# Half the clears of the spare tile, one-hots from 16-bit columns in the order (column, edge), and ranks by 13 products

## The edit

The clear of the spare tile is done behind every second gather or scatter, and the counts that are waited for are halved. The one-hots of the edge stages become [edge, node, tile] in place of [edge, tile, node]: both operands and the result are bf16, and the innermost run is that of the 8 tiles, for which a column tile of 128 x 128 x 8 bf16 is filled once per stage (in PSUM for tent and spline, by 8 transposes). The products and transposes on TensorE read a one-hot with a stride of 8 elements, and ScalarE's widening copies turn the order back. The spline stage makes its one-hot in bf16 and ScalarE widens it. The node numbers are kept in bf16 (`lo_s`, `lo_d`); turn and first sum copy them ahead of the one-hot. In the place stage the ranks come from 13 products a group, whose moving operand is repeated by a stride of zero, in place of 44, and the total becomes the ninth of the ranks.

```diff
     def begin(self, pool):
-        pool.sem_inc(self.cleared, T)
+        pool.sem_inc(self.cleared, T // 2)
...
-            pool.wait_ge(self.cleared, g * T + (t + T // 2))
+            pool.wait_ge(self.cleared, g * (T // 2) + (t + T // 2) // 2)
...
     def clear(self, pool, t):
-        pool.memset(self.of[:, t, :], 0.0).then_inc(self.cleared, 1)
+        if t % 2 == 1:
+            pool.memset(self.of[:, t, :], 0.0).then_inc(self.cleared, 1)
...
-def one_hot(k, dve, out, lo, column=None):
-    return dve.tensor_tensor(out, mid(k.column[:] if column is None else column, T), last(lo, LO), ALU.is_equal)
+def columns(k, ph):
+    return sb(k, ph, "column16", [LO, LO, T], BF16)
+
+
+def fill_columns(k, dve, c, column16):
+    c.after(dve.tensor_copy(column16[:], last(k.column[:], T)))
+
+
+class PsumColumns:
...
+        self.rows = sb(k, ph, "rows", [LO, T, LO], BF16)
+        self.of = pb(k, ph, "column16", [LO, LO, T], BF16)
...
+    def turn(self, pe):
+        flat = self.of[:].rearrange("p l t -> p (l t)")
+        pe.wait_ge(self.rowed, 1)
+        for j in range(T):
+            m = self.k.nc.tensor.transpose(flat[:, j * LO:(j + 1) * LO], self.rows[:, j, :], self.k.ident16[:])
+        m.then_inc(self.columned, 1)
+
+
+def one_hot(dve, out, column16, lo):
+    return dve.tensor_tensor(out, column16, mid(lo, LO), ALU.is_equal)
...
-                        for t in range(T):
-                            to = rank_p[b][0:P, t // 4, (t % 4) * 2 * KEYS:(t % 4 + 1) * 2 * KEYS]
-                            nc.tensor.matmul(to, before16[:], one[:, t, :], start=True, stop=t == 0)
-                            for u in range(t):
-                                nc.tensor.matmul(to, k.ones16[:], one[:, u, :], start=False, stop=u == t - 1)
-                        for u in range(T):
-                            m = nc.tensor.matmul(total_p[b][:, 0:2 * KEYS], k.ones16[:], one[:, u, :],
-                                                 start=u == 0, stop=u == T - 1)
+                        nc.tensor.matmul(upon(0, 0, 4), before16[:], one[:, 0:4, :], start=True, stop=False)
+                        for u in range(3):
+                            nc.tensor.matmul(upon(0, u + 1, 3 - u), k.ones16[:], mid(one[:, u, :], 3 - u), start=False, stop=u == 2)
+                        nc.tensor.matmul(upon(1, 4, 5), k.ones16[:], mid(one[:, 0, :], 5), start=True, stop=False)
+                        nc.tensor.matmul(upon(1, 4, 4), before16[:], one[:, 4:8, :], start=False, stop=False)
+                        for u in range(1, T):
+                            first = max(4, u + 1)
+                            m = nc.tensor.matmul(upon(1, first, T + 1 - first), k.ones16[:], mid(one[:, u, :], T + 1 - first),
+                                                 start=False, stop=u == T - 1)
...
-        hot_d = [sb(k, ph, "hot_d", [LO, T, LO], BF16) for _ in range(8)]
+        hot_d = [sb(k, ph, "hot_d", [LO, LO, T], BF16) for _ in range(8)]
...
-                    m = nc.tensor.transpose(turned_p[:, t, :], hot_d[b % 8][:, t, :], k.ident16[:])
+                    m = nc.tensor.transpose(turned_p[:, t, :], hot_d[b % 8][:, :, t], k.ident16[:])
...
-                        nc.scalar.copy(hot_s[b][:], hot16[b][:]).then_inc(widened, 1)
+                        nc.scalar.copy(hot_s[b][:], hot16[b][:].rearrange("p l t -> p t l")).then_inc(widened, 1)
...
-                        one_hot(k, dve, hot_s[b2][:], k.head_s[:, tiles(g), SLO], column_p).then_inc(hot, 1)
+                        one_hot(dve, hot16[b2][:], column.of[:], k.lo_s[:, tiles(g)]).then_inc(hot, 1)
...
+                        act.wait_ge(hot, g + 1)
+                        nc.scalar.copy(hot_s[b % 2][:], hot16[b % 2][:].rearrange("p l t -> p t l")).then_inc(widened, 1)
```

More of the change, by code:

```diff
@@ L220, in at_block, with __init__, begin @@
     return ap[:, bass.ds(v, 1), :].rearrange("p a f -> p (a f)")
-def one_hot(k, dve, out, lo, column=None):
-    return dve.tensor_tensor(out, mid(k.column[:] if column is None else column, T), last(lo, LO), ALU.is_equal)
+def columns(k, ph):
[3 more added lines that the diff above has]
+class PsumColumns:
+    def __init__(self, k, ph):
+        self.k = k
+        self.rows = sb(k, ph, "rows", [LO, T, LO], BF16)
+        self.of = pb(k, ph, "column16", [LO, LO, T], BF16)
+        self.rowed, self.columned = ph.sems("rowed", "columned")
+    def begin(self, dve):
+        for j in range(T):
+            m = dve.tensor_scalar(self.rows[:, j, :], self.k.ones16[:], self.k.eighth[:], float(j * (LO // T)), ALU.mult, ALU.add)
+        m.then_inc(self.rowed, 1)
+        dve.wait_ge(self.columned, 1)
+    def turn(self, pe):
+        flat = self.of[:].rearrange("p l t -> p (l t)")
+        pe.wait_ge(self.rowed, 1)
+        for j in range(T):
+            m = self.k.nc.tensor.transpose(flat[:, j * LO:(j + 1) * LO], self.rows[:, j, :], self.k.ident16[:])
+        m.then_inc(self.columned, 1)
+def one_hot(dve, out, column16, lo):
+    return dve.tensor_tensor(out, column16, mid(lo, LO), ALU.is_equal)
 def constants_phase(k, weights, x):
@@ L233, in constants_phase @@
     k.lane = sb(k, None, "lane", [LO, 1])
+    k.eighth = sb(k, None, "eighth", [LO, 1])
     k.ident = sb(k, None, "ident", [LO, LO])
@@ L274, in _ @@
                 dve.wait_ge(made, 3)
-                dve.tensor_copy(k.lane[:], lane_i[:])
+                c.after(dve.tensor_copy(k.lane[:], lane_i[:]))
+                c.after(dve.tensor_scalar(lane_i[:], lane_i[:], 3, None, ALU.logical_shift_right))
+                dve.tensor_copy(k.eighth[:], lane_i[:])
                 c.after(dve.tensor_copy(k.column[:], col_i[:]))
@@ L522, in place_phase @@
         rank_p = [pb(k, ph, f"rank_p{b}", [LO, 2, 512]) for b in range(2)]
-        total_p = [pb(k, ph, f"total_p{b}", [LO, 512]) for b in range(2)]
         column_p = pb(k, ph, "column_p", [LO, 512])[:, 0:KEYS]
@@ L580, in _, with upon @@
                         one = s.one[b]
-                        for t in range(T):
-                            to = rank_p[b][0:P, t // 4, (t % 4) * 2 * KEYS:(t % 4 + 1) * 2 * KEYS]
-                            nc.tensor.matmul(to, before16[:], one[:, t, :], start=True, stop=t == 0)
-                            for u in range(t):
-                                nc.tensor.matmul(to, k.ones16[:], one[:, u, :], start=False, stop=u == t - 1)
-                        for u in range(T):
-                            m = nc.tensor.matmul(total_p[b][:, 0:2 * KEYS], k.ones16[:], one[:, u, :],
-                                                 start=u == 0, stop=u == T - 1)
+                        def upon(half, first, count):
+                            at = rank_p[b][0:P, half, (first - 4 * half) * 2 * KEYS:(first - 4 * half + count) * 2 * KEYS]
+                            return at.rearrange("p (t h) -> p t h", t=count)
+                        nc.tensor.matmul(upon(0, 0, 4), before16[:], one[:, 0:4, :], start=True, stop=False)
[7 more added lines that the diff above has]
+                                                 start=False, stop=u == T - 1)
                         m.then_inc(ranked, 1)
@@ L765, in turn_phase @@
         row = [sb(k, ph, "row", [LO, T, D_W]) for _ in range(4)]
-        hot16 = [sb(k, ph, "hot16", [LO, T, LO], BF16) for _ in range(2)]
+        hot16 = [sb(k, ph, "hot16", [LO, LO, T], BF16) for _ in range(2)]
         hot_s = [sb(k, ph, "hot_s", [LO, T, LO]) for _ in range(2)]
@@ L771, in turn_phase @@
         held_p = pb(k, ph, "held_p", [LO, 512])
-        pair, column_p = held_p[:, 0:T * 25].rearrange("p (t x) -> p t x", t=T), held_p[:, 256:256 + LO]
+        pair = held_p[:, 0:T * 25].rearrange("p (t x) -> p t x", t=T)
+        column16 = columns(k, ph)
         sp_ = Spline(k, ph)
@@ L801, in _ @@
                 c = Chain(dve, own)
-                dve.tensor_copy(column_p, k.column[:])
+                fill_columns(k, dve, c, column16)
                 c.after(dve.memset(sums[:], 0.0))
@@ L813, in _ @@
                         dve.wait_ge(loaded[b], i * 16 + 16)
-                        one_hot(k, dve, hot16[b2][:], row[b][:, :, SLO], column_p).then_inc(hot, 1)
+                        c.after(dve.tensor_copy(k.lo_s[:, tiles(g)], row[b][:, :, SLO]))
+                        one_hot(dve, hot16[b2][:], column16[:], k.lo_s[:, tiles(g)]).then_inc(hot, 1)
                         sp_.cell(dve, c, row[b][:, :, UVW:SRC])
@@ L849, in _ @@
                         for t in range(T):
-                            m = nc.tensor.transpose(turned_p[:, t, :], hot16[b2][:, t, :], k.ident16[:])
+                            m = nc.tensor.transpose(turned_p[:, t, :], hot16[b2][:, :, t], k.ident16[:])
                         m.then_inc(turned, 1)
@@ L906, in first_sum_phase @@
         row = [sb(k, ph, "row", [LO, T, D_W]) for _ in range(4)]
-        hot_d = [sb(k, ph, "hot_d", [LO, T, LO], BF16) for _ in range(2)]
+        hot_d = [sb(k, ph, "hot_d", [LO, LO, T], BF16) for _ in range(2)]
```

(38 more changed lines are left out.)

12 lines of the change are left out of this document (5 added, 7 removed).

## What the kernel has to compute

```python
agg = jax.ops.segment_sum(x[src], dst, num_segments=N_NODES)            # GIN
e = jax.ops.segment_max(e, dst, num_segments=n)                          # attention: maxima, sums by dst
...
xj = x[edge_index[1]]                                                    # tent weights
msg = basis[:, 0:1] * (xj @ w2[0])
for k in range(1, k1 * k2):
    msg = msg + basis[:, k:k + 1] * (xj @ w2[k])
out = jax.ops.segment_sum(msg, edge_index[0], num_segments=n_nodes)
...
gathered = z[col[:, None] * K + idx]                                     # spline, K = 125
msg = jnp.einsum('es,eso->eo', basis, gathered)
out = jax.ops.segment_sum(msg, row, num_segments=N)
```

## Where the time went without the edit

| | us |
|---|---|
| time, median of 3 runs (10374.70 to 10377.14) | 10376.03 |
| the profiled execution's own time | 10374.36 |
| its span in the profile | 10372.6 |
| GpSimd busy | 7124.9 (69%) |
| VectorE busy | 6788.9 (65%) |
| TensorE busy | 5565.9 (54%) |
| ScalarE busy | 2942.8 (28%) |
| all 4944 clears of the spare tile | 1377.0 |

### Profiler output for the unedited kernel

The page is one execution under the profiler, slowest core; times in us unless marked ns, Lnnn a source line. Parts: engine busy times, 40 slices in busy tenths (PEclk is TensorE's granted clock), DMA queues, the critical chain, the costliest instruction groups (busy, mean ns, idle before and its releaser), DMA issues. The chain is left out here.

```text
span 10372.6 us, 152846 instructions
## 1 busy us (share of the span) xinstructions
PE 5565.9 (54%) x36304; PEld 4649.1 (45%) x36433; DVE 6788.9 (65%) x16516; ACT 2942.8 (28%) x7350; POOL 7124.9 (69%) x10729
## 2 busy tenths in 40 slices
PE   4333255554666665767674666666544444753333
PEld 3333244443544443455553666666434444433332
DVE  6555477775522222688887888888567777656666
ACT  0000022221144442122222777777421111410000
POOL 3888788885088885688884555555158888058887
PEclk8555556555577775666665555555565555865555
DMA  6332222221666764233334999999332223888887
GB/s 205 124 123 78 63 67 70 69 68 54 184 247 249 252 247 119 66 82 85 82 82 136 351 352 353 355 352 351 113 98 50 48 47 45 321 288 236 236 236 207
DMA packets 894626, 1760.55 MB, mean 170 GB/s; under 512 B 486978, under 2 KB 487287, under 8 KB 889896
## 3 DMA queue, kind: packets, MB, share of 16 engines
q0 software_dynamic: 317952, 1023.05, 31.5%
q1 hardware_dynamic: 537384, 598.27, 17.3%
q10 hardware_dynamic: 39168, 138.04, 3.4%
HBM read 1150.36 MB, written 611.50 MB: 170 GB/s over the span
## 5 line engine op out<-in xcount | busy, mean ns | idle before, releaser
L1694 POOL DMA_INDIRECT got<-corners,now x1664 | 1700.9, 1022 | 1399.7 <-DVE now L1682 645.3
L1694 POOL DMA_INDIRECT got<-node_rows,now x1664 | 1683.1, 1011 | 733.1 <-issue 666.4
L146 POOL MEMSET spare<- 128x192 f32 x4944 | 1377.0, 279 | 2.7
L1694 POOL DMA_INDIRECT got<-patches,now x832 | 810.5, 974 | 442.1 <-DVE now L1682 281.2
L2464 PE MATMUL sum_p<-msg_s,hot_s 128*128 128x64 f32 x3328 | 734.2, 422 | 509.3 <-DVE msg_s L1942 509.3
L2464 PEld LDWEIGHTS sum_p<-msg_s,hot_s 128*128 128x128 f32 x3328 | 717.7, 332 | 515.2 <-issue 515.2
L893 POOL DMA_INDIRECT d_rows<-row x832 | 820.5, 986 | 184.1 <-issue 150.5
L647 POOL DMA_INDIRECT s_rows<-row_now,pos_i x784 | 758.3, 967 | 158.2 <-issue 129.6
L2020 PE MATMUL acc_p<-msg,hot_s 128*128 128x32 f32 x1664 | 376.2, 402 | 797.7 <-DVE msg L1950 797.7
L2020 PEld LDWEIGHTS acc_p<-msg,hot_s 128*128 128x128 f32 x1664 | 362.7, 330 | 812.0 <-issue 812.0
L1739 DVE TENSOR_TENSOR a<-a,sum_p 128x64 f32 x832 | 183.9, 221 | 822.4 <-issue 357.5
(11 more groups left out here) (417 smaller groups left out, 14281.7 us busy)
## 6 DMA issues: line engine op xcount, KB each, us to landing
corners<-z SPq DMA_DIRECT2D x245, 960.0 KB
corners<-z SPq DMA_DIRECT2D x98, 864.0 KB
d_rows<-empty ACTq DMA_DIRECT2D x32, 1586.0 KB
row<-d_rows SPq DMA_DIRECT2D x104, 488.0 KB
corners<-z SPq DMA_DIRECT2D x49, 672.0 KB
s_rows<-empty ACTq DMA_DIRECT2D x32, 962.0 KB
row<-s_rows SPq DMA_DIRECT2D x104, 296.0 KB
got<-node_rows,now POOLq DMA_INDIRECT x1664
```

Of the source, the lines that this page charges most:

```text
L146: pool.memset(self.of[:, t, :], 0.0).then_inc(self.cleared, 1)
L1694: pool.indirect_dma_start(out=to[b][:, t, :], out_offset=None, in_=table, in_offset=bass.IndirectOffsetOnAxis(ap=indices.now[b][:, t:t + 1 ...
```

## Measured

Run time went down by 3.5%.

The changed kernel takes 10010.58 us, the median of 4 runs (10003.12 to 10013.57), against 10375.37 us for the kernel before beside it: a ratio of 0.9647 with a 95% interval of 0.9631 to 0.9664, 365 us less. The profiled execution has a span of 10010.8 us against 10372.6.

The account below looks back on a forecast made before the run. GpSimd was taken to pace five stages and VectorE only the score stage. Clears 298 us, one-hots 60 and first sum 10 made 368 at most; less about a fifth, 295 us, so 10080 us, range 9980 to 10220.

Parts of the forecast that it names:

- the fifth that was taken off for other reasons: Off the 368 us total, for stages whose gathers collide with transfers or which another engine stops: leaves 295 us.
- A dropped clear gives 0.145 us: GpSimd's gathers and scatters: gather, clear and gap take 1.39 us, a gather behind a gather 1.24 to 1.25 with its gap.
- Place, turn, second sum, tent and spline are paced by GpSimd: In these five stages GpSimd sets the pace, so 2056 dropped clears at 0.145 us give about 298 us.
- The one-hots only add slack in the stages that GpSimd paces: Outside score, the shorter VectorE one-hots only keep VectorE from becoming the limit; no gain counted.
- The one-hot falls by half, 0.6 us, and gives 60 us in the score stage: Score stage, paced by VectorE: 104 one-hots of 1.22 us each fall by 0.6, 60 us; its dropped clears give nothing.
- The 13 products give nothing: Place stage: the 13 rank products shorten TensorE's work, but GpSimd sets the end, so no gain.
- The first sum may give 10 us: First sum stage, bound by its loads: a gain of perhaps 10 us.
- The way to the other side: Rival: a gather directly behind another stretches to 1.28 us, 0.19 us worse 2056 times, so 10770 us; chance of slower 0.05.

## Looking back

### Why the prediction was right in its time, and wrong in several of its stages

The time was forecast as 10080 us with a range of 9980 to 10220, and 10010.58 us was measured: faster by 365 us where 295 was said. The main cause is the clears, 188 us when they alone are halved. The one-hots and ranks without the halved clears give 156 us, of which about 60 come from a loop of the score stage that happened to be moved in VectorE's program. Both together give 21 us more than the sum of the two, mainly in the score and tent stages. The moved loop was not forecast. Without it the kernel would have come out near 10070 us, by an estimate from these numbers, and that near the forecast is luck in part: the fifth that was taken off for other reasons covers the 30 us that the turn stage lost.

**A dropped clear gives 0.145 us, because the gap before a gather grows from 0.16 to 0.30 us when no clear stands there.** The mechanism was right, the size a little high. In the place stage 392 dropped clears gave 49.8 us, 0.127 each, and in spline 416 gave 53.0, 0.127 each.

**Place, turn, second sum, tent and spline are paced by GpSimd, so the clears give 298 us in them, of which a fifth was taken off: 238.** The sum came out (the five stages gave 233.8 us), the shares did not, so the sum is luck. The step failed in the tent stage: that GpSimd sets the pace there was read from its busy time, 84% of the stretch, without following VectorE. In the tent stage of the kernel before, VectorE waited for gathered rows only 12.6 us in all, so VectorE set the pace. With the clears alone halved tent gave 15 us, with the one-hots alone made cheaper 31, after which GpSimd was the limit, and 60 by both. The fifth was taken off for collisions with transfers in spline, and was not needed there: spline gave all it could at 0.81 of its DMA engines.

**The one-hots only add slack in the stages that GpSimd paces.** This step failed, in both directions. A gather or scatter that begins while VectorE runs an instruction with two inputs in SBUF lasts longer. In the turn stage the new one-hot reads both operands from SBUF where the old one had its column in PSUM: the scatters went from a mean of 986 to 1031 ns, and turn gave 17.8 us, where 60 less a fifth was counted. With the old one-hot put back in that stage alone, the scatters took 995 ns, the stage fell by 30 us to 1135.2 and the kernel to 9981.16 us. With the column of the tent and spline stages moved from PSUM to SBUF and nothing else, spline took 22 us more and tent 5. In the second sum the one-hot had both operands in SBUF before and after, and there its shorter time helped, as the old one had stretched gathers to as much as 2.0 us: with the one-hots alone changed, the stage's 832 gathers fell from 828 to 802 us and the stage by 16. The GPSIMD Engine Reference of the Trainium skill (Specifications) says that GpSimd shares its SBUF interfaces with VectorE, with contention with VectorE instructions that have two SBUF inputs. The trace agrees: scatters of 1.20 and 1.45 us in place of 0.98 beside such a one-hot.

**The one-hot falls by half, 0.6 us, and gives 60 us in the score stage, whose clears are off the path.** This term had the right mechanism and a wrong size: 1.22 us became 0.69, and 104 times 0.53 is 55 us, but the stage gave 126.8. What was missing was the fetching of code. VectorE's loop of 8 groups stopped at each of its 12 returns, for 3.6 and then 2.0 us with no semaphore to wait for, 67 us in all, while 98 packets ran on the instruction queue q14; after the change it was 8 us and 36 packets. This comes from where the loop lies and not from the work in it: 20 clears of one element ahead of the loop of the old kernel made it 63 us faster (10317.0 us, 38 packets), and 64 of them ahead of the loop of the new one made it 53 us slower (10063.7 us, 97 packets). The page of the kernel before had shown the 98 packets, and its trace the idle time put down to "issue". In Runtime: NRT & Kernel Launch of the Trainium skill, the section Instruction fetch mechanics has it that a taken branch whose target is outside the window of pages held forces a fetch before execution goes on. The trace agrees, with the stop of 3.57 us at the loop's first instruction and a packet of q14 inside it. Stops (59 us) and one-hots (56) leave about 12 us of the stage's gain; VectorE's other instructions there were busy 9 us less.

**The 13 products give nothing, since GpSimd sets the end of the place stage.** Right: 1054.3 us with them, 1051.9 with the old 44 and the same clears.

**The first sum may give 10 us.** It did not: 210.6 us became 212.1. Its loads pace it: VectorE, whose one-hots got shorter, waited for them 105 us in place of 81.

**The way to the other side, a gather stretched behind another gather, at 10770 us.** It did not come: gathers that follow one another take 0.95 us, as before. It rested on one gather of 1.28 us in the message stage of the kernel before, and that one was not stretched by the gather ahead of it. VectorE was just then in a run of products of 1.22 us each with both inputs in SBUF, and the next gather took longer still:
```profile
6028.19 4.62 DVE L1935 TENSOR_TENSOR got<-got,weight 128x1024 f32<-128x1024 f32 x4
...
6028.95 1.28 POOL L1694 DMA_INDIRECT got<-corners,now  x1 [0.30 <-issue]
6030.53 1.96 POOL L1694 DMA_INDIRECT got<-corners,now  x1 [0.30 <-issue]
```
So the row that fed this rival was the sign of what later cost the turn stage 30 us.

With the clears alone halved, the score stage is 13 us longer than before. Its stops for code are 6 us longer there (73.5 in all against 67.4) and VectorE is busy 3 us longer; the rest, and why the stops grew, remain open. The exact rule by which a loop's place decides was not worked out either; the two shifts show only that it does.

### What to carry to other kernels

When GpSimd issues gathers back to back, count an instruction between two of them at its length less the gap that it takes over (0.28 less 0.14 us here). Before calling GpSimd the pace of a stage, look at how long the engine that uses the rows waits for them: 12.6 us in a stage of 1198 means that GpSimd is not the limit, however busy it is. Keep one operand of VectorE's long two-input operations in PSUM beside such gathers, or make the operation short. For a long unrolled loop, read the packets of the instruction queue and the idle time called "issue" at its first instruction; if it fetches its code at each turn, a few instructions ahead of it may be worth more than work taken out.

### What the runs showed of the hardware

- An unrolled VectorE loop of 8 groups in the score stage lost 67 us at its 12 returns to fetching its code, and 20 or 64 small instructions ahead of it switched that off or on.
- A gather or scatter that begins during a VectorE operation with two SBUF inputs lasts longer by almost the rest of that operation: 0.22 us of 0.34 left, 0.47 of 0.58. With one input in PSUM a scatter kept its 0.98 us. One that begins ahead of the operation kept it too.
- GpSimd's gap before a gather is 0.16 us behind a clear and 0.30 behind another gather, so that a clear of 0.28 us between two costs 0.14.
- It goes the other way too: in the score stage of the kernel before VectorE's casts of 128x16 elements took 0.17 us when GpSimd was idle, and up to 0.43 when they began while it issued a gather.
- ScalarE's widening copy of 1024 elements took 2.01 us reading bf16 with a stride of 8 elements, where the contiguous one took 1.05. The spline stage was no longer for having it (1099.2 us, and 1098.4 with the clears alone halved); it was not tried alone in turn and tent.
- TensorE's weight loads of a bf16 one-hot read with a stride of 8 took 169 ns, where the contiguous ones took 109 (first sum) and 121 (second sum); the first sum, at a granted clock of 0.50 both times, was not longer by more than 1.5 us for it.
